# Two heads per product of the last attention, on the two partition halves of TensorE, with slots in a new order

### What does this kernel compute?

```python
def _L1_attn_ref(hidden_states, basis_w, core, head_residual, v_w, v_b, o_w, o_b):
    ...
    latent = jnp.einsum('btc,rc->btr', hidden_states, basis_w)          # R = 64
    core_sym = 0.5 * (core + core.T)
    centered = head_residual - head_residual.mean(axis=0, keepdims=True)
    head_mats = core_sym[None] / float(H) + centered                    # H = 16 heads
    lt = jnp.einsum('btr,hrs->bhts', latent, head_mats)
    att = jnp.einsum('bhts,bus->bhtu', lt, latent) * (1.0 / math.sqrt(R))
    causal = jnp.tril(jnp.ones((T, T), jnp.bool_))
    att = jnp.where(causal[None, None], att, jnp.float32(-jnp.inf))
    att = jax.nn.softmax(att, axis=-1)
    v = (hidden_states @ v_w.T + v_b).reshape(B, T, H, head_dim).transpose(0, 2, 1, 3)
    y = att @ v                                                         # head_dim = 8
    y = y.transpose(0, 2, 1, 3).reshape(B, T, C)
    return y @ o_w.T + o_b

x = x + _L0_attn_ref(xn, ...) + _L0_ffn_ref(xn, ...)
xn = _layernorm(x, axis=-1)
x = x + _L1_attn_ref(xn, ...) + _L1_ffn_ref(xn, ...)                    # experts: top 2 of 8
```

### What was edited?

Two heads now share a product's time slot: head `2m` on partitions 0 to 63 and head `2m + 1` on partitions 64 to 127, each as a 64-row product that writes a bank of its own. A score is four such terms (high by high, high by low, low by high, and the shift rows), where it was a 128-row and a 66-row product. The mask is added with two short products for each half, on blocks as well as on scores, and the masked maximum with its accumulator read on VectorE becomes a plain maximum over two banks. ScalarE and VectorE handle two banks in one instruction. The 40 chunks and 48 blocks of a step are replaced by 12 slots; each has two score pairs, the values of the slot before, two block pairs and at most one small use. All of these but the values take their two banks from one rotation of three pairs. The shift (the negated maxima, turned and written into rows by a DMA) is made in two halves for each step, one in slot 5 and one in slot 0 of the next. The copy of the values for each group is gone. GpSimd sets more constants. The experts start at the head of step 1.

```diff
-        lt_hl = carve(2 * HG * SEQ // 2, F16).rearrange("p (k h t) -> p k h t", k=2, h=HG)
-        lt_hm = carve(2 * HG * SEQ // 2, F16).rearrange("p (k h t) -> p k h t", k=2, h=HG)
+        V_ALL = NT * HEADS * (HD + 1)
+        v_flat = carve(V_ALL + 32)
+        v9 = v_flat[:, 0:V_ALL].rearrange("p (n h c) -> p n h c", h=HEADS, c=HD + 1)
+        lt_hi, lt_lo, shift_rows = [carve(2 * 2 * SEQ // 2, F16) for _ in range(3)]
+        lt_hi, lt_lo, shift_rows = [t.rearrange("p (k c m t) -> p k c m t", k=2, c=2, m=2) for t in (lt_hi, lt_lo, shift_rows)]
...
-        late = sb("late", [P, 512], BF16)
-        late16 = sb("late16", [P, P], BF16)
-        ident16 = sb("ident16", [P, P], BF16)
+        heads_hi = sb("heads_hi", [P, HEADS * RANK], F16)
+        key_mask, query_mask, ident16 = [[sb("%s%d" % (n, i), [P, P], BF16) for i in range(2)]
+                                         for n in ("key_mask", "query_mask", "ident16")]
+        shift_unit = sb("shift_unit", [P, P], F16)
...
+        SLOTS = [(0, j, P * j, 512 - P * j) for j in range(4)] + [(1, j, max(512, P * j), min(512, SEQ - P * j)) for j in range(TB)]
+        NS = len(SLOTS)
+        BLOCKS = [(3, 0), (2, 0), (1, 0), (0, 0), (4, 0), (5, 0), (6, 0), (7, 0), (7, 1), (6, 1), (5, 1), (4, 1)]
+        PROLOGUE = ([("latent", 0, 0)] + [("block", 0, x, m) for x in range(4) for m in range(2)]
+                    + [("shift", 0, 0), ("latent", 0, 1)] + [("block", 0, x, m) for x in range(4, NS) for m in range(2)]
+                    + [("shift", 0, 1), ("latent", 1, 0)])
+
+        def small_uses(q, x):
+
+            return ([("shift", q, 1)] if x == 0 and q > 0 else []) + \
+                   ([("latent", q + 1, 1)] if x == 2 and q + 1 < NG else []) + \
+                   ([("output", q - 1)] if x == 3 and q > 0 else []) + \
+                   ([("shift", q + 1, 0)] if x == 5 and q + 1 < NG else []) + \
+                   ([("latent", q + 2, 0)] if x == 10 and q + 2 < NG else [])
+
+        def all_uses():
+            yield from PROLOGUE
+            for q in range(NG):
+                for x in range(NS):
+                    for m in range(2):
+                        yield "score", q, x, m
+                    for m in range(2):
+                        if q + 1 < NG:
+                            yield "block", q + 1, x, m
+                    yield from small_uses(q, x)
+            yield "output", NG - 1
...
+        def banks_of(use):
+
+            first = 2 * (PLACE[use] % 3)
+            return first, PS[:, first:first + 2, :]
...
+            def wait_for_banks(use):
+                u = PLACE[use]
+                if u >= 3:
+                    before = ORDER[u - 3]
+                    pe.wait_ge(exp1_done if before[0] == "score" else aux_free, COUNT[before])
+
+            def latent_heads(q, half):
+                use = ("latent", q, half)
+                wait_for_banks(use)
                 b, g = group_of(q)
+                first, _ = banks_of(use)
+                cols = slice(b * SEQ + 512 * half, b * SEQ + 512 * half + 512)
+                for m in range(2):
+                    two_heads = slice((g * HG + 2 * m) * RANK, (g * HG + 2 * m + 2) * RANK)
+                    pe.matmul(PS[:, first + m, :], heads_hl[:, two_heads], lat_hi[:, cols], start=True, stop=False)
+                    mm = pe.matmul(PS[:, first + m, :], heads_hi[:, two_heads], lat_lo[:, cols], start=False, stop=True)
+                mm.then_inc(aux_full, 1)
+
+            def block(q, x, m):
+                use = ("block", q, x, m)
+                wait_for_banks(use)
+                i, c = BLOCKS[x]
+                if x in (0, 4) and m == 0:
+                    pe.wait_ge(aux_free, COUNT["latent", q, i // 4])
                 b, _ = group_of(q)
+                first, _ = banks_of(use)
+                own = (i + 1) * P - 512 * c <= 512
+                halves = [slice(64 * half, 64 * half + 64) for half in range(2)]
+                for half, rows in enumerate(halves):
+                    mm = pe.matmul(PS[:, first + half, 0:width], lt_hi[rows, q % 2, i // 4, m, (i % 4) * P:(i % 4 + 1) * P],
+                                   lat_hi[rows, b * SEQ + c * 512:b * SEQ + c * 512 + width], start=True, stop=not own)
+                if own:
+                    for x2 in range(2):
+                        for half, rows in enumerate(halves):
+                            skip = 64 if half != x2 else 0
+                            mm = pe.matmul(PS[:, first + half, width - P + skip:width], ident16[x2][rows, :],
+                                           query_mask[x2][rows, skip:], start=False, stop=(x2 == 1))
+                mm.then_inc(aux_full, 1)
+
+            def turn_shift(q, half):
+                use = ("shift", q, half)
+                wait_for_banks(use)
+                pe.wait_ge(max_ready, 5 * q + (2 if half == 0 else 5))
+                first, _ = banks_of(use)
+                stand_alone(pe, passed_pe)
+                pe.transpose(PS[0:32, first, 0:P // 2].bitcast(F16),
+                             shift[:, q % 2, half, :, :, :, :].rearrange("p h r m i -> p (h r m i)"),
+                             identh[:]).then_inc(aux_full, 1)
...
+            def scores(q, x, m):
+                use = ("score", q, x, m)
+                wait_for_banks(use)
+                c, j, lo, width = SLOTS[x]
+                if x in (0, 4) and m == 0:
+                    pe.wait_ge(aux_free, COUNT["latent", q, c])
+                    pe.wait_ge(shift_loaded[c], 32 * (q + 1))
                 b, _ = group_of(q)
+                first, _ = banks_of(use)
+                keys, queries = slice(b * SEQ + j * P, b * SEQ + (j + 1) * P), slice(lo - 512 * c, lo - 512 * c + width)
+                own = lo == j * P
+                halves = [slice(64 * half, 64 * half + 64) for half in range(2)]
+                for n, (left, right) in enumerate(((lat_hi, lt_hi), (lat_hi, lt_lo), (lat_lo, lt_hi), (shift_unit, shift_rows))):
+                    for half, rows in enumerate(halves):
+                        mm = pe.matmul(PS[:, first + half, 0:width], left[rows, keys] if n < 3 else left[rows, :],
+                                       right[rows, q % 2, c, m, queries], start=(n == 0), stop=(n == 3 and not own))
+                if own:
+                    for x2 in range(2):
+                        for half, rows in enumerate(halves):
+                            cols = P if half != x2 else 64
+                            mm = pe.matmul(PS[:, first + half, 0:cols], ident16[x2][rows, :], key_mask[x2][rows, 0:cols],
+                                           start=False, stop=(x2 == 1))
                 mm.then_inc(score_done, 1)
 
+            def values(q, x):
+                c, j, lo, width = SLOTS[x]
+                pe.wait_ge(exp1_done, COUNT["score", q, x, 1])
+                if j == 0:
+                    if q == 0 and c == 0:
                         pe.wait_ge(L[1]["routed"], 1)
+                    if q > 0:
+                        pe.wait_ge(oT_ready, 2 * (q - 1) + c + 1)
+                b, g = group_of(q)
                 for h in range(HG):
 
+                    v0 = ((b * TB + j) * HEADS + g * HG + h) * (HD + 1)
+                    mm = pe.matmul(PS[32 * h:32 * h + 32, 6 + c, lo - 512 * c:lo - 512 * c + width],
+                                   v_flat[:, v0:v0 + 32], prob1[:, x % 2, h, 0:width],
+                                   start=(j == 0), stop=(x in (3, NS - 1)), tile_position=(0, 32 * h))
+                mm.then_inc(pv1_done, 1)
...
+                for x in range(NS):
+                    scores(q, x, 0)
+                    scores(q, x, 1)
+                    if x > 0:
+                        values(q, x - 1)
+                    elif q > 1:
+                        values(q - 1, NS - 1)
+                    if q + 1 < NG:
+                        block(q + 1, x, 0)
+                        block(q + 1, x, 1)
+                    for use in small_uses(q, x):
+                        small(use)
+            values(NG - 1, NS - 1)
+            turn_out(NG - 1)
...
+            def latent_hi(q, half):
+                use = ("latent", q, half)
+                act.wait_ge(aux_full, COUNT[use])
+                _, banks = banks_of(use)
+                act.activation(lt_hi[:, q % 2, half, :, :], banks, ACT.Copy).then_inc(lt_hi_done, 1)
+
+            def exps(q, x, m):
+                use = ("score", q, x, m)
+                width = SLOTS[x][3]
+                act.wait_ge(score_done, COUNT[use])
+                if m == 0 and q * NS + x >= 2:
+                    act.wait_ge(pv1_done, q * NS + x - 1)
+                _, banks = banks_of(use)
+                act.activation(prob1[:, x % 2, 2 * m:2 * m + 2, 0:width], banks[:, :, 0:width],
                                ACT.Exp, scale=RANK ** -0.5).then_inc(exp1_done, 1)
...
+            def latent_rest(q, half):
+                use = ("latent", q, half)
```

(176 more changed lines are left out.)

291 lines of the change are left out of this document (73 added, 218 removed).

### What did one profiled run look like?

One profiled execution on the slowest core, in us unless ns is written; L12 is line 12 of the kernel. 1 busy time (PEld: TensorE's weight loads), 2 busy tenths in 40 slices (PEclk: granted clock), 3 DMA queues, 4 the chain that ended last, 5 costly groups with the idle time before them and its releaser, 6 DMA issues. The chain is left out here.

```text
span 1408.1 us, 29513 instructions
## 1 busy us (share of the span) xinstructions
PE 1231.6 (87%) x8699; PEld 712.6 (51%) x8700; DVE 1037.4 (74%) x3004; ACT 798.5 (57%) x1887; POOL 340.6 (24%) x339
## 2 busy tenths in 40 slices
PE   5677799998984567899999999999999999999997
PEld 4455577775663312377774444444444444444435
DVE  6845477875667898766666888788888888888843
ACT  4445366665443506655555666566665566655764
POOL 0077544444674067500001010011110111101130
PEclk9889999999997858999999999999999999999998
DMA  9422121111111013222220000000000000000002
GB/s 317 190 92 93 47 58 56 56 56 38 44 48 57 0 43 103 74 58 61 61 60 22 2 9 5 5 9 9 9 7 4 8 9 9 7 3 9 9 24 60
DMA packets 65677, 64.55 MB, mean 46 GB/s; under 512 B 11280, under 2 KB 57048, under 8 KB 65456
## 3 DMA queue, kind: packets, MB, share of 16 engines
q1 hardware_dynamic: 55056, 37.16, 8.9%
q0 software_dynamic: 10528, 26.23, 5.8%
HBM read 33.86 MB, written 29.23 MB: 45 GB/s over the span
## 5 line engine op out<-in xcount | busy, mean ns | idle before, releaser
L1339 ACT ACTIVATE arena<-PS 128x384 f32<-128x384 f32 (+3 forms) x768 | 346.0, 492 | 214.1 <-PE PS L1219 193.0
L1215 PE MATMUL PS<-arena 128*128 128x384 f16 (+3 forms) x768 | 255.0, 332 | 8.9 <-ACT arena L1339 7.3
L1195 PE MATMUL PS<-arena 128*128 128x512 f16 (+3 forms) x768 | 232.5, 339 | 31.2 <-DVE arena L1403 16.6
L1216 PE MATMUL PS<-arena 66*128 66x384 f16 (+3 forms) x768 | 254.1, 331 | 0.0
L364 POOL DMA_INDIRECT gat<-slots_out,slot x64 | 60.5, 945 | 719.3 <-DVE X L1012 540.1
L1423 DVE TENSOR_REDUCE maxima<-PS 128x1 f32<-128x512 f32 x256 | 160.1, 682 | 9.8 <-PE PS L1195 9.8
L510 PE MATMUL PS<-weights,xeT 128*128 x852 | 162.9, 328 | 4.2 <-ACT xeT L658 0.6
L351 POOL DMA_INDIRECT slots_in<-XN,slot x128 | 131.9, 1030 | 134.4 <-DVE slot L870 87.2
L1236 PE MATMUL PS<-arena 128*32 128x512 f32 (+3 forms) x1536 | 163.7, 498 | 0.4 <-ACT arena L1339 0.4
L1215 PEld LDWEIGHTS PS<-arena 128*128 128x128 f16 x768 | 74.8, 97 | 146.0 <-ACT arena L1339 85.9
L1195 PEld LDWEIGHTS PS<-arena 128*128 128x128 f16 x768 | 74.5, 98 | 138.7 <-DVE maxima L1423 35.5
(11 more groups left out here) (177 smaller groups left out, 2054.9 us busy)
## 6 DMA issues: line engine op xcount, KB each, us to landing
slots_in<-gat POOLq DMA_DIRECT2D x2, 4608.0 KB, 22.4
xe<-slots_in SPq DMA_DIRECT2D x142, 64.0 KB, 1.8
slots_out<-ye SPq DMA_DIRECT2D x142, 64.0 KB, 1.5
arena<-in_w_in SPq DMA_DIRECT2D x4, 816.0 KB
arena<-in_b_in SPq DMA_DIRECT2D x1, 3264.0 KB, 21.0
arena<-in_w SPq DMA_DIRECT2D x4, 704.0 KB, 4.3
X<-in_x SPq DMA_DIRECT2D x4, 512.0 KB, 6.3
slots_in<-XN,slot POOLq DMA_INDIRECT x128, 2.2
```

The source lines that it names most:

```text
L1195: fill(u, lambda: pe.matmul(PS[:, bank, 0:width], lt_hl[:, k, h, i * P:(i + 1) * P], lat_hi[:, bass.ds(b * SEQ + c * 512, width)], start=T ...
L1215: pe.matmul(where, lat_hi[:, keys], lt_hl[:, k, h, queries], start=True, stop=False)
L1216: mm = pe.matmul(where, lat_lo[0:RANK + 2, keys], lt_hm[0:RANK + 2, k, h, queries], start=False, stop=(lo > 0))
L1339: act.activation(prob1[j % 2][:, h, lo:lo + width], PS[:, e % 3, 0:width], ACT.Exp, scale=RANK ** -0.5).then_inc(exp1_done, 1)
```

### What were the times without the change?

| | |
|---|---|
| time, median of 3 runs | 1409.92 us (1406.91 to 1411.06) |
| time of the profiled execution / its span | 1409.92 us / 1408.1 us |
| PE busy | 1231.6 us, 87% |
| DVE busy | 1037.4 us, 74% |
| ACT busy | 798.5 us, 57% |
| POOL busy | 340.6 us, 24% |

### Did it help?

The kernel now needs 7.2% more time.

The changed kernel took 1509.62 us, median of 4 runs (1506.19 to 1515.81), beside 1408.41 us of the kernel before (4 runs); the ratio is 1.0721 with a 95% interval of 1.0681 to 1.0762. The profiled execution took 1515.81 us, with a span of 1514.0 us. Its page: the span, the totals, and the busy tenths of TensorE in 40 slices.

What follows compares the result with a forecast made beforehand. The prediction took TensorE to bound the sixteen steps. A gain of 4 us over fourteen steps and about 13 us in the prologue and step 0 gave 1410 - 17 = 1393 us, range 1340 to 1440.

Steps and rivals of the forecast that it cites:

- the halves of a product pair: TensorE's steps: the two 64-row products of a pair run side by side, scores staying at 15.4 us; no overlap, one chance in twelve.
- The forecast for the products: TensorE's products in a step after the change: 36.6 us, plus 0.8 for narrow slots.
- what was there to gain: A step before the change: 43.2 us, of which 37 are TensorE's products by columns and 6 waits for readers of banks.
- The forecast's own way to a slow result: Steps: short masks and single-half weight loads cost 3 us more each and the shift waits aren't absorbed, giving 1440 us.
- the forecast of a step: A step after the change: near 42.9 us, a gain of 4 us over fourteen steps.
- the two shift waits: TensorE reaches each of two shifts right after two block pairs whose maxima it needs, waiting about 2.5 us each time.
- what a wait costs: TensorE in the steps: taken as at full clock, with about 2.5 us for each shift wait and no clock term.
- the other waits: TensorE's waits in a step apart from those for the shift: put at 0.5 us.
- the prologue and step 0: Before the later steps: VectorE's savings count directly there, about 13 us.

### Why was the prediction wrong?

**The main cause.** The change made the kernel 101 us slower because TensorE reaches the transpose of the negated maxima right behind two block pairs whose maxima it needs: 2.6 to 2.7 us of idleness twice in a step, and behind 24 of 28 such waits the granted clock was at half, for 3 to 7 us. With the same products and only the shift moved ahead of the slot's block pairs, the kernel took 1402.8 us instead of 1509.6. The shift's waits came to 81.2 us in 29 in the changed kernel; with filler products in them, which hold the clock at 1.00 but save no waiting, it took 1469.6 us, so that the clock's share alone is 40 us. Within the changed kernel, the one step with no stretch at half clock took 47.0 us and those with two took 51.2. The kernel before, given one such wait of 2.2 us a step, went from 1410 to 1457.9 us.

**Right: the halves of a product pair.** The forecast was that two 64-row products on the partition halves run side by side and that the scores stay at their price. Three pairs of 256 columns take 0.35 us, 0.117 us a pair, and at full clock three pairs of 512 columns take 0.66 us, 0.22 a pair, which is what one 128-row product of 512 columns takes. The Trainium skill, page "TensorE: Matmul & The Clock Gate", section "Part 3: Packing small matmuls — row/col tiling", states that small products placed on different tiles of the array run concurrently; the trace agrees. With the shift moved, TensorE's busy time is 359.1 of 400 us in steps of 42.4 us, 38.1 us a step. The forecast for the products was 37.4 us, 0.7 too little.

**Wrong, beside it: what was there to gain.** The forecast counted 37 us of products by their columns in a step before, and took the other 6 us for waits. TensorE was busy 377.7 of 400 us in steps of 43.4, which is 41.0 us of products and 2.4 us of idle time. So the products fell by 2.9 us where the forecast had them rise by 0.4, and there were only 2.4 us of waits to save where it saw 6. The forecast's own way to a slow result, 1440 us by short masks and weight loads that cost 3 us more, is not what happened: with them in full the products take 38.1 us. That the kernel with the shift moved comes near the forecast of a step (42.4 for 42.9) is luck: it has 4.5 us more of products and other waits, and none of the 5 us of shift waits.

**Right: the wait, by itself.** The forecast named the two shift waits of about 2.5 us each. They measured 2.6 us each (81.2 us in 29, less the one of 7.4 us, by 28).

**Wrong: what a wait costs.** The forecast charged the two waits with their own length, 5 us a step, and put the fall of the clock behind them at nothing. It had read "at full clock" from the steps before as if it were a property of the stage. There TensorE's longest wait from 900 to 1300 us was 0.8 us; with waits of 2.6 to 2.7 us put in, the clock went to half in or just behind most of them and stayed there for 3 to 7 us in which the engine was busy nearly throughout. Filling the wait took 3.3 us off a step. The Trainium skill, in "TensorE: Matmul & The Clock Gate", section "Why this matters for your kernels", warns of long idle gaps between bursts of matmuls because the clock drops. The traces agree that it drops, but gaps of 2.2 and of 2.6 to 2.7 us, shorter than those that it warns of, were enough in most cases.

**Wrong: the other waits.** The forecast put all waits but those of the shift at 0.5 us a step, because VectorE's and ScalarE's loads fall. They do fall (VectorE from 83 to 64 of 100 us, with the shift moved), but with the shift moved TensorE is still idle 10.2% of a step, 4.3 us, where the kernel before had 5.6%, 2.4 us. Of its 41 us of idle time in 400, 20.6 were waits for VectorE's subtraction on a latent's banks and 15.2 waits for its maxima; in the kernel before these were 9.7 and 8.7 of 22 us. A likely reason, not tried apart, is that one reader's pass (1.22 us for a two-bank maximum, 1.02 then 1.22 for a latent) stands between two uses of a pair, and only three pairs turn for scores, blocks and small uses together. The kernel with the shift moved saves 2.9 us of products in a step and gives 1.9 of it back here; 1.0 us times thirteen is 13 us, of which the last step, 47.9 us with its wait of 7.4 us for a shift behind the experts' combining, takes back 4.5, and it is 7 us faster than the kernel before. Alternating score and block pairs in it did not get the waits back (1404.8 us). Moving the latents took 9.6 us off the changed kernel, and there the waits for the subtraction fell from 16.2 to 2.4 us in 400; with the shift moved too it was not tried. Which arrangement would get the rest back is open.

**Wrong, and small: the prologue and step 0.** They were to save 13 us. The first score product starts at 530.4 us (536.5 before), but the first product of the experts at 591.4 (595.2 before): 4 us less, and the kernel before had done slot 0 of step 1 by then. VectorE's busy time from 480 to 590 us did fall, from 100.0 to 75.5 us, but that did not count directly.

Put together: a step was forecast at 42.9 us, and the steps from 900 to 1300 us took 51.2. Of the 8.3 us, 0.7 is products (38.1 for 37.4, from the kernel with the shift moved), 0.3 the shift waits (5.3 for 5.0), 2.8 other waits (3.3 for 0.5), and 4.5 the clock, by which busy time rose from 38.1 to 42.6 us. Over all fourteen steps the mean is 50.6, since the clock fell less in the first three. Fourteen times 7.7 us over the forecast is 108 us, and about 9 us are the prologue: 1393 + 117 = 1510.

### What carries over to other kernels?

A product whose input is the result of an engine that has only just been handed its work belongs as late as its own deadline allows, with other products in front of it: here moving one small transpose ahead of four products of the same slot was worth 7%. Charge a wait of two to three us on a busy TensorE with about one and a half times its length: an estimate from these runs, where 5.3 us of waits made a step 8.0 us longer (50.4 against 42.4, the last step left out) and 2.2 us made one 3.3 us longer (46.7 against 43.4). And when two products are merged into a pair, look at what their shared banks wait for: shorter work for the reader is not a shorter distance between filling and reuse.

### What did the runs show of the hardware that was not expected?

- An idle time of TensorE of 2.6 to 2.7 us was followed by half clock in 24 of 28 cases, and one of 2.2 us, in the kernel before with an early shift, in 9 of 14. The granted clock fell during the idle time (0.89 and then 0.50 before a restart at 1101.6 us) or up to some 1.5 us after it (restarts at 1124.2 us and, in the kernel before with an early shift, 1109.0 and 1016.4).
- The stretches at half clock had two lengths, 3 to 3.5 us and 6.5 to 7 us, with TensorE busy in nearly all of it.
- Twelve 128-row products in the idle time held the clock at 1.00 in all steps up to the last.
- A long wait is not needed: in the kernel before, the clock was at half from 880 to 883 and from 1098.5 to 1101.5 us. TensorE's longest wait in the five us ahead was 0.84 us, and each time the clock fell as eight 128-column float32 products began.
